# The first layer's loop over pairs of hyperedges: another order of the products, joins, industry part and masks

### What does this kernel compute?

```python
h = x @ W
alpha = softmax(where(H.T > 0, leaky_relu(h @ a_node, 0.2)[None, :], NEG))   # 64 x 1024
agg = alpha @ h                                                              # 64 x 64
beta = sigmoid((h @ a_gn)[None, :] + (agg @ a_ge)[:, None])                  # 64 x 1024
all_he = elu(beta[..., None] * h[None] + (1 - beta[..., None]) * agg[:, None, :])
industry = (adj / max(adj.sum(-1), 1)[:, None]) @ (x @ W_ind)
se = tanh(elu(agg) @ fcW + fcb) @ av
coefs1 = softmax(where(H > 0, se[None, :], NEG))                             # 1024 x 64
g = einsum("ne,enf->nf", coefs1, all_he)
pair = stack([industry, g], axis=1)
coefs2 = softmax(tanh(pair @ fcW + fcb) @ av, axis=-1)
x = layernorm(x + (coefs2[..., None] * pair).sum(1))
```

### Which lines change?

The product of pair j comes five steps behind y (LAG) and the ring has 10 buffers. GpSimd does all 32 joins, and its product kept comes after pair 5 and not after pair 1. VectorE's softmax of the coefficients and its part coef_lo come one step later. The coefficient's spread goes to the coef bank or, for pairs 28 and 30, to the first beta bank; beta keeps the first bank alone up to the last pair. The degrees, the turned sums, the sums of kept (share) and the turns of the industry part are done two tiles a step or four, and the last product of the industry part and its tanh stand behind the last pair's exponential. TensorE gets eight more filler matmuls in steps 3 and 4. The rest products go in three steps behind the last beta. The two halves of the gate's sum lie in two banks. Each of the eight masks gets a place between other ScalarE work behind the loop. On GpSimd straight comes before the centring of x.

```diff
-RING = 9
+RING = 10
...
-        gT_ps, ug_ps = beta_ps[0][0:F, :], beta_ps[1]
+        gT_ps, ug_ps = beta_ps[0][0:F, :], coef_ps
...
-        share_ps, d_ps, squares_ps = ind_ps[:, 0:NT], coef_ps[:, 512:512 + NT], coef_ps
+        share_ps, d_ps, squares_ps = ind_ps[:, 512:512 + NT], [ind_ps[:, 512 * n:512 * n + 4] for n in range(2)], coef_ps
...
-        by_vector = [2, PAIRS - 1]
+        by_vector = []
...
-        ALONE = range(4, 29)
+        ALONE, LAG = range(4, PAIRS), 5
...
@@ gpsimd
-                if s == 1:
+                if s == 5:
                     pool.wait_ge(S["coef_lo"], 1)
                     pool.tensor_tensor(kept[:, :], coef[:, :].bitcast(F32), beta_whole[:, :], ALU.mult).then_inc(S["kept_done"], 1)
...
+            pool.wait_ge(S["share_done"], 1)
+            pool.tensor_tensor(straight[:, :, :], rows[:, :, 0:F], share[:, :].unsqueeze(2).broadcast_to([128, NT, F]),
+                               ALU.mult).then_inc(S["straight_done"], 1)
             pool.wait_ge(S["summed"], 2)
             pool.tensor_tensor(k.x[:, :, :], k.x[:, :, :], total_x[:, :].unsqueeze(2).broadcast_to([128, NT, F]),
                                ALU.subtract).then_inc(S["centred"], 1)
-            pool.wait_ge(S["share_done"], 1)
-            pool.tensor_tensor(straight[:, :, :], rows[:, :, 0:F], share[:, :].unsqueeze(2).broadcast_to([128, NT, F]),
-                               ALU.mult).then_inc(S["straight_done"], 1)
...
@@ tensor
             def coef_target(j):
-                return coef_ps if j < PAIRS - 4 else beta_ps[j % 2]
+                return beta_ps[0] if j in (PAIRS - 4, PAIRS - 2) else coef_ps
...
-            for s in range(PAIRS + 5):
+            for s in range(PAIRS + LAG):
                 if s + 1 < PAIRS:
                     wait(pe, S["y_done"], home_free(s + 1))
-                    if s + 1 == ALONE.stop:
-                        pe.wait_ge(S["ti_done"], 2)
-                        pe.wait_ge(S["share_done"], 1)
                     spread(beta_ps[beta_home(s + 1)], s + 1, beta, S["beta_f"])
...
+                if s == 3:
+                    keep_busy(pe, g_ps[:, 0:512], ones, 6)
                 if s == 4:
-                    pe.wait_ge(S["y_done"], 4)
-                    pe.wait_ge(S["adjT_in"], 16 * NT)
-                    degrees(0, range(3))
...
+                    keep_busy(pe, g_ps[:, 0:512], ones, 2)
...
-                if s == 22:
-                    pe.wait_ge(S["sums_done"], 2)
-                    for t in range(NT):
-                        last = pe.matmul(ind_ps[:, F * t:F * t + F], sums_sb[:, tile(t)], k.two[:, :], start=True, stop=True)
-                    last.then_inc(S["sumsT_f"], 1)
-                if s in (24, 25):
-                    n = s - 24
-                    pe.wait_ge(S["indT_done"], 2)
-                    pe.matmul(ind_ps[:, HALVES[n]], fcW[0:F, :], indT[:, HALVES[n]], start=True, stop=True).then_inc(S["ui_f"], 1)
-                if s == 26:
-                    pe.wait_ge(S["ti_done"], 1)
-                    pe.wait_ge(S["kept_done"], 1)
-                    ones_over(range(4))
-                if s == 27:
-                    ones_over(range(4, NT)).then_inc(S["share_f"], 1)
-                i = s - 5
+                if s == 22:
+                    pe.wait_ge(S["sums_done"], 1)
+                    pe.wait_ge(S["kept_done"], 1)
+                    ones_over(range(0, 2))
+                if 23 <= s < 27:
+                    pe.wait_ge(S["sums_done"], 2)
+                    last = sums_turned(range(2 * s - 46, 2 * s - 44))
...
+                if 27 <= s < 30:
+                    last = ones_over(range(2 * s - 52, 2 * s - 50))
...
+                if s == 30:
+                    pe.wait_ge(S["ind_done"], 1)
+                    ind_turned(range(4))
+                if s == 31:
+                    pe.wait_ge(S["share_done"], 1)
+                    ind_turned(range(4, NT)).then_inc(S["indT_f"], 1)
+                j, i = s - LAG + 1, s - LAG - 1
...
+                if s == PAIRS + LAG - 2:
+                    pe.wait_ge(S["indT_done"], 2)
+                    for ch in HALVES:
+                        pe.matmul(ind_ps[:, ch], fcW[0:F, :], indT[:, ch], start=True, stop=True).then_inc(S["ui_f"], 1)
...
             for n in range(2):
                 pe.wait_ge(S["tg_done"], n + 1)
-                if n == 1:
-                    pe.wait_ge(S["gate_tanh"], 1)
                 for t in range(4 * n, 4 * n + 4):
-                    last = pe.matmul(d_ps[:, t:t + 1], tg[:, tile(t)], half_av[:, 1:2], start=False, stop=(t == NT - 1), skip_group_check=True)
+                    last = pe.matmul(d_ps[n][:, t % 4:t % 4 + 1], tg[:, tile(t)], half_av[:, 1:2], start=False, stop=(t % 4 == 3),
+                                     skip_group_check=True)
                 last.then_inc(S["d_f"], 1)
+                if n == 0:
+                    own_part(range(7, NT))
...
             square_of(0)
-            pe.wait_ge(S["gate_tanh"], 2)
             square_of(4)
@@ scalar
+            act.wait_ge(S["indT_f"], 1)
+            for ch in HALVES:
+                act.activation(indT[:, ch], ind_ps[0:F, ch], ACT.Copy).then_inc(S["indT_done"], 1)
             act.wait_ge(S["adj_in"], 16 * NT)
-            for t in range(NT):
-                act.activation(k.mask[:, t, :], k.mask[:, t, :], ACT.Copy, bias=MASKED, scale=-MASKED)
+            made_mask(range(2))
+            for n, ch in enumerate(HALVES):
+                act.wait_ge(S["ui_f"], n + 1)
+                act.activation(ti[:, ch], ind_ps[:, ch], ACT.Tanh, bias=fcb).then_inc(S["ti_done"], 1)
+            made_mask(range(2, 5))
             for n, ch in enumerate(HALVES):
                 act.wait_ge(S["gT_f"], n + 1)
                 act.activation(gT[:, ch], gT_ps[:, ch], ACT.Copy).then_inc(S["gT_done"], 1)
             for n, ch in enumerate(HALVES):
                 act.wait_ge(S["ug_f"], n + 1)
                 act.activation(tg[:, ch], ug_ps[:, ch], ACT.Tanh, bias=fcb).then_inc(S["tg_done"], 1)
+            made_mask(range(5, 6))
             for n in range(2):
                 t = slice(4 * n, 4 * n + 4)
                 act.wait_ge(S["d_f"], n + 1)
-                act.activation(gate[:, t], d_ps[:, t], ACT.Tanh).then_inc(S["gate_tanh"], 1)
+                act.activation(gate[:, t], d_ps[n], ACT.Tanh).then_inc(S["gate_tanh"], 1)
+                if n == 0:
+                    made_mask(range(6, 7))
             norm.squares(act, 0)
             norm.squares(act, 1)
+            made_mask(range(7, 8))
@@ vector
-            for s in range(PAIRS + 4):
+            for s in range(PAIRS + LAG):
...
-                if s == 1:
+                if s == 2:
                     dve.wait_ge(S["coef_exp"], 1)
...
-                if s == 3:
+                if s == 4:
                     dve.wait_ge(S["coef_hi"], 1)
...
-                j = s - 4
+                j = s - LAG
                 if 0 <= j < PAIRS:
                     dve.wait_ge(S["coef_f"], j + 1)
                     joined(dve, j)
```

More of the change, by code:

```diff
@@ L401, in ones_over, with sums_turned, ind_turned @@
                 return last
+            def sums_turned(tiles):
+                for t in tiles:
+                    last = pe.matmul(ind_ps[:, F * t:F * t + F], sums_sb[:, tile(t)], k.two[:, :], start=True, stop=True)
+                return last
+            def ind_turned(tiles):
+                for t in tiles:
+                    last = pe.transpose(ind_ps[0:F, tile(t)], ind_rows[:, t, :], k.ident[:, :])
+                return last
             pe.wait_ge(S["v_lo"], 1)
-            for s in range(PAIRS + 5):
+            for s in range(PAIRS + LAG):
                 if s + 1 < PAIRS:
                     wait(pe, S["y_done"], home_free(s + 1))
-                    if s + 1 == ALONE.stop:
-                        pe.wait_ge(S["ti_done"], 2)
-                        pe.wait_ge(S["share_done"], 1)
                     spread(beta_ps[beta_home(s + 1)], s + 1, beta, S["beta_f"])
@@ L414, in _ @@
                     keep_busy(pe, g_ps[:, 0:512], ones, 3)
-                if s == 2:
                     pe.wait_ge(S["coef_done"], 1)
@@ L420, in _ @@
                     last.then_inc(S["coefT_f"], 1)
+                if s == 3:
+                    keep_busy(pe, g_ps[:, 0:512], ones, 6)
                 if s == 4:
-                    pe.wait_ge(S["y_done"], 4)
-                    pe.wait_ge(S["adjT_in"], 16 * NT)
-                    degrees(0, range(3))
[L425 to L433, removed]
+                    keep_busy(pe, g_ps[:, 0:512], ones, 2)
+                if 13 <= s < 18 and s != 14:
                     pe.wait_ge(S["deg_row_done"], 1)
-                    n = max(0, s - 13)
+                    n = max(0, s - 14)
                     last = sums(1, range(2 * n, 2 * n + 2))
-                    if s == 16:
+                    if s == 17:
                         last.then_inc(S["sums_f"], 1)
-                if s == 13:
```

(133 more changed lines are left out.)

### What did one profiled run look like?

How to read it: one execution, slowest core, us unless ns; L and a number is a source line. 1 busy time by engine, 2 the same in 40 slices (tenths; PEclk the granted TensorE clock), 3 DMA queues, 4 the chain that set the end, 5 groups by cost and what they waited for, 6 DMA issues and landing times. The chain is left out here.

```text
span 456.1 us, 6485 instructions; the slowest of 8 cores (453.6 to 456.1 us)
## 1 busy us (share of the span) xinstructions
PE 417.1 (91%) x2251; PEld 322.8 (71%) x2251; DVE 365.3 (80%) x582; ACT 324.7 (71%) x508; POOL 212.7 (47%) x180
## 2 busy tenths in 40 slices
PE   6959999999989999999999999999999994989993
PEld 5634788777866787878787887878875773844782
DVE  6788999889758989999898989999955976854512
ACT  4576999879547888878788878878854972485231
POOL 2649899997016053445443453445513303184201
PEclk9995999999859999999999999999999997899998
DMA  4997300000000102221213112100100000000000
GB/s 104 248 220 138 78 12 1 0 1 0 2 0 0 25 23 25 25 14 14 20 23 25 23 25 23 25 15 11 24 1 1 1 0 1 1 1 1 0 1 23
DMA packets 13955, 13.43 MB, mean 29 GB/s; under 512 B 8482, under 2 KB 9698, under 8 KB 13922
## 3 DMA queue, kind: packets, MB, share of 16 engines
q1 hardware_dynamic: 11618, 6.72, 10.1%
q0 software_dynamic: 2304, 6.29, 6.3%
HBM read 14.82 MB, written 0.29 MB: 33 GB/s over the span
## 5 line engine op out<-in xcount | busy, mean ns | idle before, releaser
L1113 DVE TENSOR_TENSOR heads_PTl<-heads_T_ps,heads_PTh 128x512 fp32r<-128x512 f32 x128 | 83.6, 685 | 10.1 <-ACT heads_PTh L1008 10.1
L1108 DVE CUSTOM_DVE_ANT_0 heads_neg<-layer_S_ps,program_mask 128x1024 f32<-128x1024 f32 x64 | 77.6, 1216 | 10.0 <-PE layer_S_ps L910 9.2
L1008 ACT ACTIVATE heads_PTh<-heads_T_ps 128x512 fp32r<-128x512 f32 x128 | 69.1, 589 | 22.2 <-PE heads_T_ps L922 21.9
L1017 ACT ACTIVATE heads_P<-heads_neg,heads_nmax 128x1024 f32<-128x1024 f32 x64 | 74.0, 1156 | 12.9 <-DVE heads_nmax L1108 10.4
L276 POOL TENSOR_TENSOR first_y<-first_y,first_e 128x1024 f32<-128x1024 f32 x30 | 72.1, 2438 | 11.2 <-ACT first_e L571 11.1
L910 PE MATMUL layer_S_ps<-heads_x_cols,heads_y_st 128*128 128x512 f32 x256 | 70.6, 399 | 3.3 <-DVE heads_y_st L1071 2.6
L922 PE MATMUL heads_T_ps<-program_ident,heads_P 128*128 128x128 f32 x512 | 68.4, 274 | 1.9 <-DVE heads_PTl L1113 1.9
L922 PEld LDWEIGHTS heads_T_ps<-program_ident,heads_P 128*128 128x128 f32 x512 | 59.4, 141 | 12.8 <-DVE heads_PTl L1113 4.8
L910 PEld LDWEIGHTS layer_S_ps<-heads_x_cols,heads_y_st 128*128 128x128 f32 x256 | 47.1, 188 | 18.4 <-DVE heads_y_st L1071 5.6
L933 PE MATMUL heads_O_ps<-heads_PTh,heads_x_rows 128*128 128x512 f32 x128 | 56.6, 442 | 0.0
L933 PE MATMUL heads_O_ps<-heads_PTl,heads_x_rows 128*128 128x512 f32 x128 | 50.6, 395 | 0.0
(11 more groups left out here) (392 smaller groups left out, 791.5 us busy)
## 6 DMA issues: line engine op xcount, KB each, us to landing
program_adjT<-in_adjT_dram POOLq DMA_DIRECT2D x8, 512.0 KB, 10.3
heads_rB<-row_dram SPq DMA_DIRECT2D x14, 256.0 KB, 4.8
program_mask<-in_adj_dram POOLq DMA_DIRECT2D x8, 256.0 KB, 19.5
program_wT<-in_WhT_dram SPq DMA_DIRECT2D x2, 256.0 KB
program_w_twice<-in_L_gnn_Wh_dram SPq DMA_DIRECT2D x2, 256.0 KB
program_x<-in_x_dram SPq DMA_DIRECT2D x1, 256.0 KB, 3.8
first_y<-in_HT_dram SPq DMA_DIRECT2D x1, 256.0 KB, 6.0
first_y<-in_xT_dram SPq DMA_DIRECT2D x1, 256.0 KB, 6.9
```

The costliest lines, as they stand in the source:

```text
L1008: act.activation(PTh[n % 4][:, :], t_bank(t_item(n // 8, n % 8))[:, :], ACT.Copy).then_inc(pt_hi, 1)
L1017: act.activation(P[c % 2][:, i % 4, :], neg[i % 2][:, :], ACT.Exp, bias=nmax[:, i % 2, :], scale=-1.0, accum_out=den[c % 2][:, i % 4:i % 4 ...
L1108: dve.tensor_tensor_reduce(neg[i % 2][:, :], S_ps[r % 2][:, :], k.mask[:, i, :], -1.0, 3.0e38, ALU.add, ALU.min, nmax[:, i % 2, :]).then_i ...
L1113: dve.tensor_tensor(PTl[n % 4][:, :], t_bank(t_item(n // 8, n % 8))[:, :], PTh[n % 4][:, :].bitcast(F32), ALU.subtract).then_inc(pt_lo, 1)
```

### How long did it take before?

| | before |
|---|---|
| time, median of 3 runs | 457.96 us (457.76 to 457.97) |
| profiled execution, its own time | 457.79 us |
| its span, slowest core | 456.1 us (453.6 to 456.1 over the cores) |
| TensorE busy | 417.1 us, 91% |
| VectorE busy | 365.3 us, 80% |
| ScalarE busy | 324.7 us, 71% |
| GpSimd busy | 212.7 us, 47% |
| granted TensorE clock, 30 to 40 us, 40 to 50 us, 50 to 115 us | 0.66, 0.83, 1.00 |

### What was expected?

The prediction took GpSimd's chain of 32 joins and two passes to bound the loop. The loop's end 5.5 us earlier plus 0.5 us behind it made 6 us at best, 5.5 likely: 452.5 us, range 449.5 to 456.5.

### Faster or slower?

The edit saved 1.7% of the run time.

The changed kernel takes 450.06 us (median), the one before in the same session 457.97 us: 0.9829 of the time, 95% interval 0.981 to 0.9848. That is 7.9 us less; the prediction had 452.5 us, in a range of 449.5 to 456.5. The profiled execution's span is 448.6 us against 456.1.

A forecast was written before the change was run, and what follows sets the result against it.

The forecast's parts named there:

- GpSimd's pace bounds the loop: Mid-loop: nothing to gain, as GpSimd needs 2.36 us a join; its 32 joins and two passes end no earlier than 106.1 us.
- 2 us of gaps: GpSimd's chain: 2 us allowed for gaps while TensorE's clock is low, so the last join ends at 108.1 us.
- one pair's product is left: Loop's end: only pair 31's product, 1.3 us, follows the last join, to 109.4 us; the loop ends about 5.5 us earlier.
- the way behind the loop: Behind the loop: two banks remove VectorE's 1.30 us idle, but a 0.96 us mask precedes each gate tanh; 0.5 us gained.
- The strongest way to end slower: Eight fillers delay the first spreads, masks push the gate chain: 5 us lost at the start, 2 behind, 459; slower 0.09.
- The size: Whole kernel: 5.5 us from the loop plus 0.5 behind it, 6 us at best, 5.5 likely, so 452.5 us.
- VectorE's join as 2.05 us of work: Loop's end before the change: VectorE ran the last join itself from 109.23 to 111.28 us, with 3.71 us of products behind.

### Why was the prediction right, and which of its terms were mis-sized?

The main cause of the gain: GpSimd's chain of 32 joins and two products sets the loop, and it now runs with 0.69 us of idle from 25.34 to 106.36 us and has only one pair's product behind it. Before, GpSimd lost 2.38 us waiting for the coefficients ahead of its product kept, and VectorE's own last join, with 3.71 us of products behind it, came after GpSimd was done. From the first join to VectorE's copy of x that opens the next layer it was 103.2 us and is 95.6 (medians over the cores), and what lies outside took 351.6 and 351.7 us.

The parts, by runs that did or undid one of them:

- The two joins alone, moved in the old kernel: 2.2 us gained (455.60 us), 2.0 of them in the loop (84.99 to 83.03 us).
- The order at the start, undone in the changed kernel: 2.8 us lost (452.90 us), of which 2.1 in the loop, as the hole of 2.38 us came back whole.
- The two banks of the gate, undone: 1.2 us lost (451.28 us), all behind the fold, the first read of the finished sum.
- The products put back from five pairs behind y to four, which also moves the last industry product: 1.3 us lost (451.34), 0.2 in the loop, 0.5 from the last join to the fold on every core, and the rest where the gate's matmuls ran at a low clock. The eight added fillers, undone: 0.9 us lost (450.96), none in the loop, and its three slowest cores are those where the gate's matmuls were slow. Why those two edits shift the clock's fall was not settled.
- The ring, the finer industry pieces, the masks' places and GpSimd's last order were not undone alone. With the lag and the fillers, the ring and the finer pieces bring about 0.1 us in the loop (82.91 against 83.03 us, both kernels with the old order at the start and all joins on GpSimd).

These need not add up, as the parts act on one another: both joins given back to VectorE in the changed kernel cost not 2.2 but 10.3 us (460.35 us).

Point by point:

- That GpSimd's pace bounds the loop and its last join can't end before 106.1 us: right, 2.36 us a join again, end at 106.36. (The sum as printed, 32 x 2.36 + 2.37 + 2.41, is 80.3 and not 80.2; 80.2 comes with the unrounded 37.70 / 16.)
- That 2 us of gaps come on top while TensorE's clock is low, hence 108.1: mis-sized, it was 0.69 us. The clock of 30 to 40 us hardly reached GpSimd: with the joins alone moved it was granted at 0.56 to 0.83 over the cores, and first join to last took 82.97 to 83.23 us, with no order by clock. One core stands out, with products four pairs behind: at 0.90 its GpSimd idled 1.75 us where the others idled 0.5, for a cause that stays open. The first join also came 0.6 us earlier on the core shown, which is another core than before and no effect of the change (medians over the cores 25.78 us before, 25.74 changed).
- That one pair's product is left, 1.3 us, and the loop ends 5.5 us earlier: right in kind. The product took 1.28 us and ended at 107.75, not 109.4. The fold then waited 1.32 us for TensorE, which was at the industry part's last product (1.98 us from 105.59) and made 16 turns only behind it; the prediction hadn't seen that. On most other cores this wait was shorter (last join to fold 2.71 us here, 1.97 in the median). Over the cores, first join to fold fell from 89.1 to 82.8 us, 6.3 us.
- That the way behind the loop gets only 0.5 us shorter, since a mask stands before each gate tanh: mis-sized, 1.3 us (14.10 to 12.81). The masks do set when the tanhs start, but the prediction left out what the old wait did on TensorE: it put the gate's second eight matmuls later, where the clock had fallen on most cores (1.83 us on the slowest core before, against 1.03 for the first eight). With one bank again they took 1.84 us on five cores, which needed 14.3 us for this way, and 1.02 us on three, which needed 13.4; the changed kernel needs 12.8.
- The strongest way to end slower, that the fillers delay the start at the low clock: it didn't occur, the clock of 30 to 40 us was 0.90 on the slowest core with them, 0.66 before. The fillers didn't do that, or only in small part: without them it was 0.83 to 1.00.
- The size: 452.5 us was forecast and 450.06 measured, inside the range. The working added up to 6 us and took 5.5 as likely; the gaps were 1.3 us too large and the way behind the loop 0.8 us too small a gain, both to the same side; TensorE's 1.32 us ahead of the fold, which it left out, takes part of that back on the slowest core.

What the prediction never priced is what two engines do to each other: it took VectorE's join as 2.05 us of work. It is 1.23 us of work and otherwise waiting for GpSimd: for one instruction in the old kernel, which GpSimd pays back with 1 us on its next one, and for all that GpSimd had left, 6.12 to 8.01 us over the cores, with the joins put back into the changed one. The forecast came out on the right side because the joins were taken away; what was forecast for the changed kernel with those joins kept, 450 to 455 us, missed the measured 460.35 by 5 to 10.

### What carries over to other kernels?

Find the engine whose chain has no slack, add up its work from the first instruction to the last, and compare the sum with where it ends: the holes in that one chain, and what is queued behind its last instruction, are what a reordering can win. Spreading work more finely on engines off that chain brought next to nothing inside the loop here (0.1 us). Before work is given to another engine, look at how the same instruction's time changes beside its neighbour: one that takes 1.2 us alone and 2.1 us in the profile is waiting for something, and can wait far longer in another order of work, as here 7.95 us.

### What did the runs show of the hardware?

- A VectorE add with both operands in SBUF took 1.23 us when issued with GpSimd idle. In the old kernel, beside GpSimd adds and products that followed one another without a hole, it took 2.03 to 2.32 us: it was let in behind the one that was running, and GpSimd's next instruction took 1 us longer (2.04 us for 1.06, and 3.35 for 2.36). With VectorE's joins put back into the changed kernel, the last of them took 6.12 to 8.01 us over the cores and was let in only when GpSimd had run out of instructions (on one core 106.53 us; it ended at 107.62). What decides between the two stays open. VectorE instructions with one operand in PSUM kept to 1.2 us beside the same adds.
- With one bank for the gate, a wait of TensorE of 0.89 us (0.60 on one core) was followed on five cores by eight small matmuls that took 1.83 or 1.84 us in place of 1.05 (granted clock 0.50 to 0.52 in 115 to 120 us), and on three by the same matmuls in 1.02 us (0.64 to 0.66). The first five needed 0.9 us more to the next layer. Behind an idle of 5.91 us, eight turns took 1.91 us in place of 1.03 (clock 0.57).
- When the clock falls in the same code differs from core to core: in the changed kernel the granted clock of 115 to 120 us was 1.00 on two cores and 0.50 to 0.67 on the others, so differences of a few tenths of a microsecond behind the loop can't be put down to an edit without a look at each core.
